# A new order of work within the slots of a software pipeline, on four engines and in its tail

### What does this kernel compute?

```python
xn = layernorm(x)
s = chunked_attention(xn)            # 8 heads of 16, chunks of 12, relative positions, softcap 50, then Wpost
y = xn
for i in range(6):                   # DEPTH
    y = attn_layer(shift_tokens(y), Wqkv[i], ...) + y
    y = ffn_layer(shift_tokens(y), ln_g[i], ln_b[i], W1[i], b1[i], W2[i], b2[i]) + y
x = x + s * silu(y)

# attn_layer: 16 heads of 64, windows of 32 tokens, each looks at itself and the window before
q, k, v = split(x @ Wqkv)
q = l2norm(q) * q_scale;  k = l2norm(k) * k_scale
q = q * cos * scale + rotate_half(q) * sin * scale       # k with 1 / scale
out = softmax(mask(8 * q @ k.T)) @ v  @ Wo
# ffn_layer: layernorm, a, gate = split(xn @ W1 + b1);  a * gelu(gate) @ W2 + b2
```

### What was edited?

The loop over steps on TensorE is written out, with one list for even and one for odd slots: scores and turned weights now follow the value projection (and, in odd slots, the down projection, which moved ahead of the values), and the variance follows the query projection. ScalarE opens a slot with the copies of turned keys and the reciprocal norms of the unit before, which stood at the slot's end; the exponentials now close it. The GELU table is loaded ahead of the copy of the turned weights. VectorE takes the feed-forward steps ahead of the key rotation, and the sum of squares behind the differences (in odd slots also behind the attention sum). GpSimd splits its rotary sums, always scales by the norms after the weights, and scales its tables in odd slots. The tail has a new order on TensorE, ScalarE and VectorE. Steps whose names are new hold the instructions that stood in the loop. No arithmetic is added or taken away.

```diff
--- before.py
+++ after.py
...
                                  stop=True).then_inc(ts["centred"], 1)
         for slot in range(NU):
-            for step in (project_queries, project_keys, variance, project_values, chunk_projections, down_projection):
-                step(slot)
-            for step in (window_scores, turn_weights) if slot % 2 else (turn_weights, window_scores):
-                step(slot)
-            for step in (chunk_step, turn_queries, up_gates, up_values, out_projection, window_values, turn_keys, centre):
-                step(slot)
-        for lag, step in ((0, turn_queries), (0, turn_weights), (0, window_scores), (0, turn_keys), (0, variance),
-                          (0, window_values), (1, window_scores), (0, up_gates), (0, up_values), (1, turn_weights),
-                          (1, out_projection), (1, window_values), (1, centre), (2, turn_weights), (2, window_values),
-                          (1, down_projection), (2, variance), (3, out_projection), (2, up_gates), (3, centre),
-                          (2, up_values), (4, variance), (0, last_back), (3, down_projection), (4, up_gates),
-                          (4, up_values), (2, last_back), (5, down_projection), (4, last_back), (6, last_back)):
+            project_queries(slot)
+            if slot % 2 == 0:
+                variance(slot)
+                project_keys(slot)
+                project_values(slot)
+                chunk_projections(slot)
+                window_scores(slot)
+                turn_weights(slot)
+                up_gates(slot)
+                chunk_step(slot)
+                turn_queries(slot)
+                up_values(slot)
+                turn_keys(slot)
+                window_values(slot)
+            else:
+                project_keys(slot)
+                down_projection(slot)
+                project_values(slot)
+                window_scores(slot)
+                turn_weights(slot)
+                turn_queries(slot)
+                out_projection(slot)
+                chunk_step(slot)
+                window_values(slot)
+                centre(slot)
+                turn_keys(slot)
+        for lag, step in ((0, variance), (0, window_scores), (0, turn_weights), (0, up_gates), (0, turn_queries),
+                          (0, up_values), (0, turn_keys), (0, window_values), (0, last_back), (1, window_scores),
+                          (1, down_projection), (1, out_projection), (1, turn_weights), (1, centre), (2, variance),
+                          (1, window_values), (2, turn_weights), (2, up_gates), (2, up_values), (2, window_values),
+                          (2, last_back), (3, out_projection), (3, down_projection), (3, centre), (4, variance),
+                          (4, up_gates), (4, up_values), (5, down_projection), (4, last_back), (6, last_back)):
...
-            nc.scalar.preload_act_table_set(GELU)
...
-            gr = group_at(slot, EXP_STEP)
-            if gr is not None:
-                act.wait_ge(cs["biases_added"], gr + 1)
-                nc.scalar.activation(probs[:], probs[:], ACT.Tanh, scale=1.0 / SOFTCAP).then_inc(cs["scores_capped"], 1)
-            biases_copied(act, slot)
-            if slot < NU:
-                nc.scalar.preload_act_table_set(LN_EXP)
+            nc.scalar.preload_act_table_set(LN_EXP)
+    def chunk_scores_capped(act, slot):
+        gr = group_at(slot, EXP_STEP)
+        if gr is not None:
...
         for slot in range(NU):
             norm = block_at(slot, NORM_SLOT)
             u = slot
-            squared_features(act, norm)
-            if has(u):
-                l, tb, hf = unit(u)
-                act.wait_ge(ts["keys_projected"], u + 1)
-                after(act, "squares_summed", u)
-                nc.scalar.activation(sq[:, 1, :], ps[:, BB, :], ACT.Square).then_inc(ts["keys_squared"], 1)
+            l, tb, hf = unit(u)
+            if slot % 2 == 0:
+                attention_out(act, u)
+                squared_features(act, norm)
+            else:
+                turned_queries(act, u - 2)
+            turned_keys(act, u - 2)
+            inverse_norms(act, u - 1)
             inverse_deviation(act, norm)
+            act.wait_ge(ts["keys_projected"], u + 1)
+            after(act, "squares_summed", u)
+            nc.scalar.activation(sq[:, 1, :], ps[:, BB, :], ACT.Square).then_inc(ts["keys_squared"], 1)
+            if slot % 2 == 1:
+                attention_out(act, u)
...
-            if has(u):
-                act.wait_ge(ts["queries_rotated"], u + 1)
-                nc.scalar.activation(sq[:, 0, :], ps[:, A, :], ACT.Square).then_inc(ts["queries_squared"], 1)
-                if slot == 0:
-                    first_weights_rounded(act, 3)
-                act.wait_ge(ts["values_projected"], u + 1)
-                nc.scalar.copy(vnat[:, u // 2 % 2, hf * S:hf * S + S], ps[:, VB, :]).then_inc(ts["values_copied"], 1)
+            act.wait_ge(ts["queries_rotated"], u + 1)
+            nc.scalar.activation(sq[:, 0, :], ps[:, A, :], ACT.Square).then_inc(ts["queries_squared"], 1)
+            if slot == 0:
+                first_weights_rounded(act, 3)
+            b = next_block(slot)
+            parts = weight_parts(slot)
+            if slot % 2 == 1:
+                next_tokens_rounded(act, b)
+                for l, part in parts[:1]:
+                    weights_rounded(act, l, part)
+                weights_copied(act, u)
+            act.wait_ge(ts["values_projected"], u + 1)
+            nc.scalar.copy(vnat[:, u // 2 % 2, hf * S:hf * S + S], ps[:, VB, :]).then_inc(ts["values_copied"], 1)
...
-            attention_out(act, u)
-            weights_copied(act, u)
...
-            for l, part in weight_parts(slot):
-                act.wait_ge(ts["projections_in"], 16 * (l + 1))
-                nc.scalar.copy(halves(wh, l, part), halves(raw, None, part)).then_inc(ts["weights_rounded"], 1)
-            gates(act, norm, slot)
+            if slot % 2 == 0:
+                if norm is not None:
+                    nc.scalar.preload_act_table_set(GELU)
+                weights_copied(act, u)
+                chunk_scores_capped(act, slot)
+                biases_copied(act, slot)
+                for l, part in parts[:1]:
+                    weights_rounded(act, l, part)
+                gates(act, norm, slot)
+            for l, part in parts[1:]:
+                weights_rounded(act, l, part)
             if slot == 0:
                 for part in (4, 5):
                     first_weights_rounded(act, part)
...
-            for step in ((exponentials_of, inverse_norms) if norm is not None else (inverse_norms, exponentials_of)):
-                if slot == 2 and step is exponentials_of:
-                    turned_copies(act, u)
-                step(act, u)
+                next_tokens_rounded(act, b)
+            if slot % 2 == 1:
+                turned_queries(act, u - 1)
+                biases_copied(act, slot)
             if slot == 0:
...
-            if norm is None:
-                biases_copied(act, slot)
...
-            if slot != 2:
-                turned_copies(act, u)
+            exponentials_of(act, u)
...
         b = NT - 3
         squared_features(act, b)
+        gate_exponential(act, b - 1)
+        turned_keys(act, NU - 2)
+        inverse_deviation(act, b)
         attention_out(act, NU)
+        inverse_norms(act, NU - 1)
+        nc.scalar.preload_act_table_set(GELU)
         weights_copied(act, NU)
-        turned_copies(act, NU)
-        inverse_deviation(act, b)
+        turned_queries(act, NU - 1)
+        gates(act, b, NU)
+        turned_keys(act, NU - 1)
         exponentials_of(act, NU)
-        gate_exponential(act, b - 1)
         attention_out(act, NU + 1)
         exponentials_of(act, NU + 1)
+        squared_features(act, b + 1)
         weights_copied(act, NU + 1)
-        gates(act, b, NU)
+        gate_exponential(act, b)
+        inverse_deviation(act, b + 1)
...
                 dve.wait_ge(ts["tables_scaled"], TB * l + tb + 1)
                 dve.wait_ge(ts["queries_projected"], u + 1)
                 rotary(0, A).then_inc(ts["queries_rotated"], 1)
-            if slot == 3:
-                sums(dve, slot - 1)
-                inverse_sums(dve, slot - 1)
-            if has(u):
-                dve.wait_ge(ts["keys_projected"], u + 1)
-                dve.wait_ge(ts["keys_squared"], u + 1)
-                rotary(1, BB).then_inc(ts["keys_rotated"], 1)
+            normalised(dve, norm)
+            fed_forward(dve, down)
+            dve.wait_ge(ts["keys_projected"], u + 1)
+            dve.wait_ge(ts["keys_squared"], u + 1)
+            rotary(1, BB).then_inc(ts["keys_rotated"], 1)
             if slot == 0:
                 first_weights_left(dve, 3)
-            normalised(dve, norm)
-            fed_forward(dve, down)
+            maxima(dve, u)
             weights_copied_on_vector(dve, u)
-            if has(u):
```

(202 more changed lines are left out.)

5 lines of the change are left out of this document (removed).

### What did one profiled run look like?

The page is one execution under the profiler, slowest core; times in us unless marked ns, Lnnn a source line. Parts: engine busy times, 40 slices in busy tenths (PEclk is TensorE's granted clock), DMA queues, the critical chain, the costliest instruction groups (busy, mean ns, idle before and its releaser), DMA issues.

```text
span 490.6 us, 15181 instructions; the slowest of 8 cores (486.8 to 490.6 us)
## 1 busy us (share of the span) xinstructions
PE 437.7 (89%) x5826; PEld 365.6 (75%) x5826; DVE 408.1 (83%) x752; ACT 391.5 (80%) x834; POOL 326.9 (67%) x310
## 2 busy tenths in 40 slices
PE   0487899999999998998999899999998999999983
PEld 0356678888888886887888778778787778878772
DVE  2588898898898897898898788888898888988667
ACT  3458778978988978978978988968989968778683
POOL 3476887767788757786676696676696776566400
PEclk9899999999999999999999999999999999999997
DMA  6854100411210412110411111321311001211000
GB/s 160 248 171 116 45 18 17 153 46 65 65 43 19 152 45 65 55 53 17 143 54 58 59 45 30 89 87 44 95 40 34 23 23 45 82 52 34 2 3 22
DMA packets 15119, 32.13 MB, mean 65 GB/s; under 512 B 2172, under 2 KB 5704, under 8 KB 14408
## 3 DMA queue, kind: packets, MB, share of 16 engines
q1 hardware_dynamic: 15048, 31.15, 21.1%
HBM read 18.78 MB, written 0.56 MB: 39 GB/s over the span
## 4 chain that ended last, share of the span: by engine, by line
ACT 32%; PE 30%; DVE 17%; issue 15%; DMA 3%; SPq 1%; POOL 0%; DVEq 0%; ACTq 0%; POOLq 0%
PE ps L306 5%; DVE ssq L1079 5%; ACT L670 4%; ACT qT L719 4%; PE ps L317 4%; PE ps L573 3%; PE ps L331 3%; PE ps L294 3%; ACT sq L766 3%; ACT gx L674 3%; DMA raw<-in_Wqkv 3%; ACT kT L725 3%; PE ps L296 3%; ACT pr L701 3%; PE ps L295 2%
## 5 line engine op out<-in xcount | busy, mean ns | idle before, releaser
L1055 DVE TENSOR_TENSOR rprod<-ps,tab 128x1024 f32<-128x1024 f32 x96 | 117.1, 1222 | 28.8 <-ACT sq L766 17.1
L1195 POOL TENSOR_TENSOR qs<-rprod 128x512 f32<-128x512 f32 x96 | 120.4, 1276 | 1.7 <-DVE rprod L1055 1.7
L1225 POOL TENSOR_TENSOR pr<-pr,rinv 128x512 f32<-128x512 f32 x48 | 50.1, 1043 | 107.0 <-DVE rinv L1005 107.0
L1211 POOL TENSOR_TENSOR qs<-qs,rr 128x512 f32<-128x512 f32 x96 | 99.7, 1049 | 21.3 <-ACT rr L709 21.3
L294 PE MATMUL ps<-wh,xl 128*128 128x512 f32 x144 | 63.7, 443 | 15.4 <-DVE wl L899 5.0
L306 PE MATMUL ps<-con,qs 128*128 128x128 f32 x384 | 62.0, 285 | 0.8 <-ACT qT L719 0.8
L1079 DVE TENSOR_REDUCE ssq<-sq 128x16 f32<-128x1024 f32 x48 | 58.5, 1219 | 1.4
L317 PEld LDWEIGHTS ps<-kT,qT 128*64 128x64 f32 x1536 | 48.7, 138 | 13.2 <-issue 13.2
L295 PE MATMUL ps<-wl,xh 128*128 128x512 f32 x144 | 57.8, 402 | 0.0
L296 PE MATMUL ps<-wh,xh 128*128 128x512 f32 x144 | 57.7, 400 | 0.0
L719 ACT COPY qT<-ps 64x512 f32<-64x512 f32 x96 | 55.3, 576 | 1.1 <-PE ps L306 0.5
(11 more groups left out here) (132 smaller groups left out, 971.4 us busy)
## 6 DMA issues: line engine op xcount, KB each, us to landing
vsh<-vnat SPq DMA_DIRECT2D x48, 192.0 KB, 2.4
raw<-in_Wqkv SPq DMA_DIRECT2D x5, 1536.0 KB, 8.8
wo<-in_Wo SPq DMA_DIRECT2D x6, 512.0 KB, 3.3
vsh<-vnat SPq DMA_DIRECT2D x36, 64.0 KB, 2.2
w<-in_W SPq DMA_DIRECT2D x6, 341.0 KB, 3.1
w<-in_W SPq DMA_DIRECT2D x6, 192.0 KB, 2.7
raw<-in_Wqkv SPq DMA_DIRECT2D x3, 256.0 KB, 6.3
raw<-in_Wqkv SPq DMA_DIRECT2D x1, 768.0 KB, 14.4
```

Of the source, the lines that this page charges most:

```text
L1055: return nc.vector.tensor_tensor(prod[:, :, j, :].rearrange("p c (h d) -> p c h d", d=DH), ps[:, bank, :].rearrange("p (h d) -> p h d", d= ...
L1195: nc.gpsimd.tensor_tensor(qs[:, u % 2, j].rearrange("p (h s d) -> p h s d", s=2, d=HALF), prod[:, 0, j].rearrange("p (h s d) -> p h s d", ...
L1211: nc.gpsimd.tensor_tensor(q3, q3, rr[:, 8 * j:8 * j + 8].unsqueeze(2).broadcast_to([P, 8, DH]), ALU.mult).then_inc(ts["normed"], 1)
```

### How fast was the old version?

| | |
|---|---|
| median of 3 runs | 490.5 us (490.27 to 490.73) |
| the profiled execution's own time | 492.37 us |
| its span, slowest core (all cores) | 490.6 us (486.8 to 490.6) |
| TensorE matmul / weight load busy | 437.7 us (89%) / 365.6 us (75%) |
| VectorE busy | 408.1 us (83%) |
| ScalarE busy | 391.5 us (80%) |
| GpSimd busy | 326.9 us (67%) |
| chain that ended last, by engine | ScalarE 32%, TensorE 30%, VectorE 17%, issue 15%, DMA 3% |

### Faster or slower?

New time over old: 0.9561, so faster.

The changed kernel takes 469.56 us (median of 4 runs) against 490.62 us for the kernel before on the same chips: ratio 0.9561, 95% interval 0.9531 to 0.9591, 21 us faster. In one of the four runs (488.64 us) one die was slowed: the median counts it, the ratio leaves it out, and the three others took 468.68 to 470.35 us.

What follows compares the result with a forecast made beforehand. The prediction took TensorE's 17.1 us of work to set each pair of slots. From 490.5 us it took 12 us of regained gaps and added 1.5 us lost in the tail, giving 480 us, range 473 to 490.

Steps and rivals of the forecast that it cites:

- faster, by 10.5 us to 480 us: Whole kernel: predicted faster at 480 us, with chances 0.82 faster, 0.06 same and 0.12 slower.
- TensorE is nearly full, so its work sets the pair after the change: Slot pairs: TensorE, busy 235.91 of 250 us, finds inputs ready nearly everywhere, so its 17.1 us set the pair.
- The two waits named: Slots: the variance's 7.9 us wait for squared features and ScalarE's 40.0 us wait for bounded squares should end.
- the third, for the key copy: Scores step in the slots: the mask matmul's wait for the key copy, 8.6 us in all, should go.
- A pair takes 18.14 us and holds 17.1 us of matrix work and 1.0 us of gaps: Pair of slots before the change: distance between two GELU table loads, split into TensorE's matrix work and gaps.
- Half of the 24.6 us of gaps come back, 12 us: TensorE's gaps in both slot stretches: half counted as regained, because VectorE comes close behind and ends odd slots late.
- The tail loses 1.5 us, as the last unit's norms stand behind five other ScalarE jobs: Tail: the last unit's norms, queued behind five other ScalarE jobs, estimated to lose 1.5 us.
- VectorE's late sums could close a ring and cost 0.3 us a pair: Slots: late sums delay GpSimd's weights and next rotary products, 0.3 us in each of 23 pairs, 497 us; slower: 0.12.

### Why the change gained twice what was predicted

**The main cause.** The new lists took the slots off a ring of waits through ScalarE and VectorE and left TensorE as the limit of most of them. Before, the chain of every pair from slot 16 on left TensorE for ScalarE, and in thirteen of these fifteen pairs it went on over VectorE: ScalarE worked through its even slot without a pause (from the squared features at 346.70 us to the end of the key copy at 356.36 us, 9.66 us, with two table loads of 1.28 us), and in the odd slot the next exponentials stood behind VectorE's sum of squares of 1.22 us. After it, the chain through nine of these fifteen pairs is TensorE's alone: 16.83 us for slots 24 and 25, where it took 17.98. In the six others, where VectorE adds up heads of the small attention, a shorter ring through VectorE, mostly with ScalarE, is left (18.20 us for slots 20 and 21, where they took 19.77). Slots 16 to 45 gave 15.4 of the 23.3 us that the 23 pairs gave in all. The five pairs of slots 6 to 15 gave 3.1 us by shorter waits within TensorE's own chain (below). The other 4.7 us or so come from slots 0 to 5, and their cause was not followed. Taking out ScalarE's table loads shows how far the limit left ScalarE: it made the kernel before 13.3 us faster, to 477.0 us (slots 16 to 45 by 10.3 us at the median core), and the changed kernel no faster (470.3 against 469.6 us; slots 16 to 45 by 0.7 us). The other part of the ring lay on VectorE: with the loads gone, the old chain ran over the sum of squares and the differences.

**No engine's list carries it.** Each list put back alone in the changed kernel costs much: ScalarE's copies 13 us, TensorE's list 19, VectorE's 29, ScalarE's whole list (with VectorE's bound of the squares moved to suit it) 79, which add up to far more than the 21 us gained. Each list brought alone to the old kernel gains nothing: ScalarE's copies 0 (491.4 us), TensorE's +19 (509.4), VectorE's +44 (534.0). The lists are one schedule: an early place on one engine pays only where the step before it on another is early too. GpSimd's list and the new tail were not tried by themselves, nor was ScalarE's whole new list in the old kernel.

**The prediction, step by step.**

- It said faster, by 10.5 us to 480 us with a range of 473 to 490. The sign held, and the time of 469.6 us, 21 us less, lay below the range.
- "TensorE is nearly full, so its work sets the pair after the change": right for fourteen of the twenty pairs from slot 6 on, and wrong for the six in which the chain still leaves it. The two waits named (squared features before the variance, bounded squares before the norms) are gone from the list, and the third, for the key copy, is gone between slots 6 and 45.
- "A pair takes 18.14 us and holds 17.1 us of matrix work and 1.0 us of gaps": this step failed twice. The pair it measured was one of the short ones: the 23 pairs average 425.9 / 23 = 18.5 us. And the 17.1 us, which counts TensorE's busy time as work, holds waits: pairs of the changed kernel take 16.83 us in all. In the stretch of the bias steps the old kernel showed TensorE busy nearly throughout,

```profile
103.00:122.00 19.00, 18.89 (x278) 15.31 (x276) 16.78 (x31) 16.57 (x37) 13.28 (x13) 1.00 0.17 57
```

  with 0.11 us idle in 19 (the columns are window, length, then busy TensorE, its weight loads, VectorE, ScalarE, GpSimd), and yet a pair there fell from 18.37 to 17.74 us. A 512-column matmul stays busy for 0.39 us in the rows while the next one starts 0.23 us behind it, so a wait of up to 0.16 us leaves no gap at all, and every longer one looks that much shorter. In the chain of that pair the variance (L429) and the mask matmul (L311) behind the down projection took, before,

```profile
103.61 0.49 PE ps L429 x2
...
113.31 0.11 issue
113.42 0.38 PE ps L311
```

  and after, on a core whose records are complete,

```profile
97.69 0.22 PE ps L429 x2
...
108.06 0.23 PE ps L311
```

  These two places gave 0.27 and 0.26 us, and only 0.11 us of it had been idle in the rows; the last 0.1 us came from the order of TensorE's own steps (see the turns below). The Trainium skill, Perfetto Trace Analysis, section Identifying the Most-Contended Engine, warns that matmul busy time is a bad measure of how close a kernel is to its roofline (the limit that the hardware sets), because matmuls are pipelined. The trace agrees that it misleads: 0.53 us of waits in a pair, where busy time left 0.11.
- "Half of the 24.6 us of gaps come back, 12 us": the term that was mis-sized. It measured 23.3 us in the slots, nearly twice that. No row stood behind the half, and the sum of gaps was no bound.
- "The tail loses 1.5 us, as the last unit's norms stand behind five other ScalarE jobs": the delay came, the loss did not come from it. On every core the last unit's scores start 25.1 us after slot 46 begins, where they started 23.7 us after it, and the row of the slowest core shows whom they await:

```profile
439.75 1.15 PE L317 MATMUL ps<-kT,qT 128*64 128x64 f32 x32 [2.01 <-ACT kT L747]
```

  But on five of the eight cores slots 46, 47 and the tail take 51.4 us, where they took 51.5, so the rest of the new tail makes up for it. The slowest core lost 2.3 us there, with a granted clock of 0.93 from 429.3 to 453.6 us, where those five had 1.00 in the same part of the tail. That the number came near 1.5 us was luck.
- "VectorE's late sums could close a ring and cost 0.3 us a pair": not so in the fourteen pairs that TensorE sets. In the six others the sum of squares (1.22 us) does lie on a ring with ScalarE, but these pairs too are shorter than before (on the slowest core by 1.1 to 1.6 us, except slots 30 to 33, told of below). VectorE sits close everywhere: its old order in the changed kernel costs 29 us.

### What carries over to other kernels?

When engines run fixed lists against each other, follow the chain of waits through one period: if it leaves the fullest engine, the period is the length of that ring, and the busy share of the fullest engine tells neither the period nor what can be gained. Take the period from the starts of a step that comes once in each, over many periods and on more than the slowest core, and TensorE's work from start to start. Reorder all lists of such a schedule together: a part of a good schedule, tried alone, can lose more than the whole gains, so a loss from one list doesn't condemn the schedule.

### What did the runs show of the hardware?

A table load costs ScalarE its own 1.28 us here and hardly more: the copy behind the load that starts at 347.89 us starts at 349.19, and the copy ahead of it had ended at 347.87. The Trainium skill, ScalarE: Activation LUTs, section What ACT_TABLE_LOAD costs, gives about 1283 ns for the load, which the trace agrees with, and a drain of about 1380 ns, which these rows don't show.

A turn of four 128x128 matmuls took 0.59 us of the chain behind scores, values or bias steps, which use half of the array or less per instruction, and 0.44 us behind a projection of full width; a first projection matmul behind the values took 0.43 us, where one inside a projection took 0.23. The new order puts turns behind full-width work twice more in a pair, which gives 0.3 us (the six turn steps of a bias pair took 3.38 us of the chain and take 3.08), but one more first projection matmul stands behind the values and takes 0.2 us of it back.

VectorE's subtraction for the token remainder (128x128) took 0.28 us at the median before and 0.74 us after, once 2.28 us, for the same operands; first the kernel before, then the changed one:

```profile
L1097 DVE TENSOR_TENSOR xl<-X,xh x23: 278/279/1131, 25.0 to 437.1; 128x128 fp32r<-128x128 f32 x23
```

```profile
L1069 DVE TENSOR_TENSOR xl<-X,xh x23: 285/735/2279, 22.1 to 411.9; 128x128 fp32r<-128x128 f32 x23
```

In sum it took 18.2 us after and 7.3 before, 10.9 us more, which is all of VectorE's growth in busy time from 408.1 to 417.9 us. It now runs beside GpSimd's subtraction for the weights and its rotary sums, and its time follows the overlap: 0.63 us with 0.48 us of a GpSimd instruction beside it, 0.77 with 0.62, and 2.28 with 2.16. Before, the only long one (1.13 us) was also the only one with more than 0.1 us of GpSimd work beside it. No run changed this alone. It is not free where VectorE is on the chain: 0.95 us of it stands in the chain of slots 20 and 21, and at slot 31 it took 2.27 or 2.28 us on five cores, whose pair of slots 30 and 31 took 19.4 us, and 1.03 us on the three others, with 18.2 us.

On these five cores TensorE then waited 1.5 us for VectorE. On the slowest core of the profiled execution, and on no other, a lower clock followed:

```profile
290.61 0.68 PE L294 MATMUL ps<-wh,xl 128*128 128x512 f32 x1 [1.47 <-DVE cob L1180]
291.10 0.63 PE L295 MATMUL ps<-wl,xh 128*128 128x512 f32 x1
```

```profile
291.00:300.00 9.00, 8.84 (x100) 7.51 (x101) 7.25 (x13) 6.77 (x13) 7.42 (x7) 0.83 0.23 52
```

The granted clock is 0.83 in the mean of these 9 us, a mix of its levels of 1.2 and 2.4 GHz, and at first matmuls start 0.42 us apart, where they start 0.23 apart at 1.00. The two pairs around it took 19.44 and 19.47 us on this core, and 18.20 and 17.88 us ten slots later. The seven other cores had 1.00 throughout; those with the same long subtraction took 19.4 and 17.9 us. So the long subtraction cost 1.2 us and the lower clock 1.6 us. Why only this core got it is open, as the same wait stood on four others.
